# A graph-and-attention layer on one core: the first pass's f16 transposes move from TensorE and ScalarE to a DMA, and VectorE's list is reordered

## What was changed

A DMA from SBUF to SBUF, issued on SyncE's queue, writes `xT` from `x16`. The transposes on TensorE, the copy on ScalarE and the PSUM bank pair between them are gone. TensorE's `h_product` now waits for that DMA, and the DMA waits until the low half is written and until the product that last read this slot of `xT` is done. The stage lists of SyncE, VectorE and ScalarE are reordered; on VectorE `norm` moves from offset 1 at the head of the list to offset 2 near its end, and `low_half` comes first.

```diff
+                def transpose(t):
+                    b = t.slot(R)
+                    sp.wait_ge(x_lo_ok, t.n + 1)
+                    stand_alone(sp)
+                    if t.base >= R:
+                        sp.wait_ge(qk_ps, t.n + 1 - R)
+                    stand_alone(sp)
+                    sp.dma_start_transpose(xT[:, b].rearrange("p a (k n) -> p (a k) n", k=KD),
+                                           x16[:, b].rearrange("p a n -> p (a n)")).then_inc(xT_in[b], 16)
...
-                over_tiles(sp, X, [(3, load), (1, load_targets), (1, store_halves), (0, store)])
+                over_tiles(sp, X, [(1, transpose), (1, store_halves), (3, load), (3, load_targets), (0, store)])
...
-                over_tiles(dve, X, [(1, norm), (-2, totals), (0, find_earlier), (-1, bias_q), (1, low_half),
-                                    (-2, reciprocals), (-1, bias_k), (0, distance_to_spare), (-1, row_max),
-                                    (2, statistics), (0, distance_if_before), (-1, less_max), (-1, column_max),
-                                    (0, target_or_spare), (2, aggregate), (0, self_loop), (0, keep_target),
-                                    (-3, low_q)])
+                over_tiles(dve, X, [(1, low_half), (-1, bias_q), (-2, totals), (-1, bias_k), (-2, reciprocals),
+                                    (-1, row_max), (2, statistics), (-1, less_max), (2, aggregate),
+                                    (-1, column_max), (0, find_earlier), (0, distance_to_spare),
+                                    (0, distance_if_before), (0, self_loop), (0, target_or_spare), (2, norm),
+                                    (0, keep_target), (-3, low_q)])
...
                 def high_half(t):
                     b = t.slot(R)
                     act.wait_ge(xn_ok, t.n + 1)
                     if t.base >= R:
-                        act.wait_ge(xT_ps, t.n + 1 - R)
+                        act.wait_ge(xT_in[b], 16 * t.uses(R))
                         act.wait_ge(x16_out[b], 16 * t.uses(R))
                     nc.scalar.activation(x16[:, b, 0, :], xn[:], ACT.Copy).then_inc(x_hi_ok, 1)
-
-                def transposed(t):
-                    b = t.slot(R)
-                    act.wait_ge(xT_ps, t.n + 1)
-                    if t.base >= R:
-                        act.wait_ge(qk_ps, t.n + 1 - R)
-                    nc.scalar.activation(xT[:, b], ps_x[:, b], ACT.Copy).then_inc(xT_ok, 1)
...
-                over_tiles(act, X, [(1, high_half), (-3, high_q), (0, h_rows), (1, transposed), (-1, exponent)])
+                over_tiles(act, X, [(-3, high_q), (0, h_rows), (-1, exponent), (2, high_half)])
...
                 def h_product(t):
                     b = t.slot(R)
-                    pe.wait_ge(xT_ok, t.n + 1)
+                    pe.wait_ge(xT_in[b], 16 * (t.uses(R) + 1))
...
-                def transposes(t):
-                    b = t.slot(R)
-                    pe.wait_ge(x_lo_ok, t.n + 1)
-                    if t.base >= R:
-                        pe.wait_ge(xT_ok, t.n + 1 - R)
-                    for half in range(2):
-                        for k in range(KD):
-                            cols = slice(k * P, (k + 1) * P)
-                            last = nc.tensor.transpose(ps_x[:, b, half, cols], x16[:, b, half, cols], f.ident16[:])
-                    last.then_inc(xT_ps, 1)
...
-                over_tiles(pe, X, [(0, h_product), (-3, q_transposes), (1, transposes), (0, qk_product)])
+                over_tiles(pe, X, [(0, h_product), (-3, q_transposes), (0, qk_product)])
```

More of the change, by code:

```diff
@@ L442, in first_pass @@
         dinv_rows = m.sb("a_dinv_rows", [P, 1])
-        ps_x = m.ps("ap_x", [P, R, 2, D], F16)
         ps_qk = m.ps("ap_qk", [P, R, D])
@@ L451, in first_pass @@
         x16_out = m.sems("a_x16_out", R)
-        (stats_ok, mv_ok, var_ok, rstd_ok, xn_ok, x_hi_ok, x_lo_ok, xT_ps, xT_ok, qk_ps, h_ps, k_ok, kmax_ok,
+        xT_in = m.sems("a_xT_in", R)
+        (stats_ok, mv_ok, var_ok, rstd_ok, xn_ok, x_hi_ok, x_lo_ok, qk_ps, h_ps, k_ok, kmax_ok,
          q_in_ok, bias_ps, bias_ok, top_ok, less_ok, exp_ok, total_ok, recip_ok, q_ok, q_ps, qT_hi_ok, qT_lo_ok,
@@ L455, in first_pass @@
             m.sem("a_" + n) for n in (
-                "stats_ok", "mv_ok", "var_ok", "rstd_ok", "xn_ok", "x_hi_ok", "x_lo_ok", "xT_ps", "xT_ok",
+                "stats_ok", "mv_ok", "var_ok", "rstd_ok", "xn_ok", "x_hi_ok", "x_lo_ok",
                 "qk_ps", "h_ps", "k_ok", "kmax_ok", "q_in_ok", "bias_ps", "bias_ok", "top_ok", "less_ok",
```

## What the kernel has to compute

```python
xn = _layernorm(x, axis=-1)                      # per row, 512 wide
h  = xn @ W                                      # 512 x 512, for the graph convolution
out = segment_sum(h[src] * norm[:, None], dst)   # with self loops
x_mid = xn @ W_in + b_in
q, k = x_mid @ Wq, x_mid @ Wk                    # 8 heads of 32 columns
q = softmax(q, axis=-1)
k = softmax(k, axis=-2)                          # over all 10000 rows
```

## Where the time went without the edit

| | before |
|---|---|
| measured time | 1136.02 us (1135.9 to 1136.36) |
| profiled execution, its own time | 1137.46 us |
| its span | 1135.6 us |
| PE / DVE / ACT / POOL busy in the span | 91% / 77% / 55% / 49% |
| mean granted TensorE clock | 0.966 |

### Profiler output for the unedited kernel

One profiled execution on the slowest core, in us unless ns is written; L12 is line 12 of the kernel. 1 busy time (PEld: TensorE's weight loads), 2 busy tenths in 40 slices (PEclk: granted clock), 3 DMA queues, 4 the chain that ended last, 5 costly groups with the idle time before them and its releaser, 6 DMA issues. The chain is left out here.

```text
span 1135.6 us, 23910 instructions
## 1 busy us (share of the span) xinstructions
PE 1028.7 (91%) x6213; PEld 582.3 (51%) x6213; DVE 876.1 (77%) x2367; ACT 620.7 (55%) x1289; POOL 552.8 (49%) x983
## 2 busy tenths in 40 slices
PE   4199999999999999995999966899999999999983
PEld 3055555555555555552444433466666666666651
DVE  4579889898898988884445427458989988998987
ACT  2255444455454445543455523577777777777762
POOL 4033332333333333332444431368878887887893
PEclk9599999999999999997999988899999999999998
DMA  3245555555555555543988883213333333333112
GB/s 85 57 172 182 178 181 185 177 186 187 184 176 185 179 178 188 187 148 120 233 235 236 229 160 112 84 57 103 105 103 111 105 110 104 111 111 102 67 63 88
DMA packets 105451, 163.69 MB, mean 144 GB/s; under 512 B 23626, under 2 KB 28793, under 8 KB 105393
## 3 DMA queue, kind: packets, MB, share of 16 engines
q1 hardware_dynamic: 94704, 152.49, 41.8%
q0 software_dynamic: 5120, 10.50, 4.4%
q10 hardware_dynamic: 5568, 0.02, 0.3%
HBM read 75.41 MB, written 87.47 MB: 143 GB/s over the span
## 5 line engine op out<-in xcount | busy, mean ns | idle before, releaser
L747 PE MATMUL ap_h<-w_hi,a_xT 128*128 128x512 f16 x632 | 189.3, 381 | 1.1 <-ACT a_xT L712 1.1
L769 PE MATMUL ap_qk<-w_hi,a_xT 128*128 128x512 f16 x632 | 188.0, 379 | 0.0
L722 ACT ACTIVATE qT_hi<-ap_q 128x256 f32 (+1 forms) x79 | 30.3, 383 | 185.7 <-PE ap_q L781 185.7
L524 POOL TENSOR_TENSOR a_q<-a_q,a_total 128x256 f32<-128x256 f32 x79 | 48.4, 613 | 167.0 <-DVE a_total L625 167.0
L747 PE MATMUL ap_h<-w_lo,a_xT 128*128 128x512 f16 x316 | 120.4, 381 | 0.0
L769 PE MATMUL ap_qk<-w_lo,a_xT 128*128 128x512 f16 x316 | 119.8, 379 | 0.0
L1470 PE MATMUL cp_z<-k_logits 128*128 128x264 f16 x948 | 119.5, 276 | 0.0
L1501 PE MATMUL cp_o<-k_logits 128*128 128x512 f16 x474 | 115.2, 379 | 0.0
L1449 PE MATMUL cp_a<-k_logits,qT_hi 128*128 128x512 f16 x316 | 107.9, 385 | 7.2 <-PEq L1119 7.2
L1743 POOL TENSOR_TENSOR k_logits<-k_logits 128x512 f32<-128x512 f32 x79 | 108.4, 1373 | 1.6 <-ACT c_x L1590 1.5
L999 PE MATMUL bp_g<-b_x,b_k_hi 128*128 128x512 f16 (+1 forms) x316 | 95.9, 385 | 11.3 <-DVE b_k_lo L920 11.3
(11 more groups left out here) (264 smaller groups left out, 2509.0 us busy)
## 6 DMA issues: line engine op xcount, KB each, us to landing
a_x<-in_x SPq DMA_DIRECT2D x78, 256.0 KB, 2.8
x_table<-a_x SPq DMA_DIRECT2D x78, 256.0 KB, 3.0
h_table<-a_h SPq DMA_DIRECT2D x78, 256.0 KB, 2.1
y_table<-a_x SPq DMA_DIRECT2D x78, 256.0 KB, 2.0
b_x<-x_table SPq DMA_DIRECT2D x78, 256.0 KB, 3.9
c_y<-y_table SPq DMA_DIRECT2D x78, 256.0 KB, 2.7
out_x<-k_logits SPq DMA_DIRECT2D x78, 256.0 KB, 2.0
k_logits<-in_L_mix_W_in SPq DMA_DIRECT2D x2, 1024.0 KB, 7.0
```

The lines of the kernel that those rows point to most:

```text
L747: last = nc.tensor.matmul(ps_h[:, b, :], xT[:, b, half, k * P:(k + 1) * P], ws[:, k, D:2 * D], start=(k == 0 and n == 0), stop=(k == KD - ...
L769: last = nc.tensor.matmul(ps_qk[:, b, :], xT[:, b, half, k * P:(k + 1) * P], ws[:, k, 0:D], start=(k == 0 and n == 0), stop=(k == KD - 1 a ...
```

## A guess before measuring

TensorE was taken to bound the first pass, with VectorE setting the pace after the change: 0.3 us x 79 = 24 us saved, less some 2 us of filling, from 1136 us to 1114 us, between 1098 and 1215.

## On the chip

New time over old: 1.0132, so slower.

The changed kernel takes 1150.87 us (median of four runs, 1149.15 to 1153.23) against 1136.19 us before. The ratio is 1.0132, with a 95% interval of 1.0115 to 1.015: it is slower by 14.7 us, where 22 us less had been forecast. The profiled execution took 1153.23 us, with a span of 1151.5 us and a granted TensorE clock of 0.963.

What follows compares the result with a forecast made beforehand.

Steps and rivals of the forecast that it cites:

- What bounds before: First pass before the change: TensorE bounds it, 5.85 us a tile, 0.45 us of it transposes, leaving 5.40 us.
- VectorE as the next limit: VectorE in the first pass: 5.25 us busy plus idle time, about 5.5 to 5.6 us a tile, sets the pace.
- the term for VectorE's idle time: VectorE's new list: an estimated 0.3 us idle a tile where low_half waits for ScalarE's high half.
- its strongest rival: Transposing DMA: tile transfers need 7 us instead of 5.4, TensorE waits for xT, 1227 us; chance of slower 0.40.
- the 2.1 us that had been reckoned free: DMA queues: busy 3.3 us a tile, leaving 2.1 us of a 5.4 us tile for the transpose.
- hid its latency: Transposing DMA: issued once the product two tiles back frees xT, needed 5.4 us later; latency up to that hides.
- the expected gain: Whole kernel: 0.3 us saved a tile over 79 tiles, 24 us, less some 2 us of filling.
- the 36 us that the removal could give: TensorE's eight f16 transposes: 0.45 us a tile over 79 tiles, the most their removal gives.

## Looking back

### Why the prediction was wrong

**The main cause.** The kernel became slower because VectorE, in its reordered list, waited twice a tile for an answer of another engine that too little listed work covers, and so VectorE, not TensorE or the DMA, set the pace. In the changed kernel VectorE is busy 286.05 / 54.8 = 5.22 us a tile and idle 0.80 us: 0.42 us at `low_half` for ScalarE's high half, 0.34 us at `norm` for GpSimd's `rs`, and 0.04 us of the rest. That makes the 6.02 us of a tile, against 5.85 us before, and (6.02 - 5.85) x 79 = 13 us of the measured 14.7 us. The same reordered lists with the transposes left on TensorE gave 1146.64 us (before: about 1136 us) with the same two waits. The DMA transposes with VectorE's and ScalarE's old lists gave 1126.23 us: there the wait for `rs` stayed (0.41 us) and the one for the high half was 0.09 us. So the new order made the wait for the high half, and the wait for `rs` comes in either order once TensorE is quicker than before. Moving `low_half` alone behind two other stages brought the changed kernel from 1150.87 to 1114.95 us.

**What bounds before: right.** The prediction put TensorE at 5.85 us a tile, 0.45 us of it for the transposes, and a floor of 5.40 us without them. With DMA transposes, `low_half` moved behind two stages and `low_q` moved ahead of `norm`, about three tiles in four took 5.39 to 5.40 us.

**VectorE as the next limit: right in kind, wrong in size.** This is the step that failed: the term for VectorE's idle time, put at 0.3 us a tile, measured 0.80 us. The prediction saw that `low_half` would wait for the high half, and guessed 0.3 us for it. It could have been read off the trace before, by setting operation against operation: the high half takes 0.63 us and needs two handoffs, `low_q` takes 0.42 us, and its start overlaps the end of `norm`. In the changed kernel's timeline `norm` starts at 308.12 and `low_half` at 309.36 us, which is 0.55 us of `norm`, 0.63 us of the high half and 0.06 us between them; `low_q` runs from 308.58 to 309.00, and 0.36 us stay empty. The mean over the stretch is 0.42 us. The second wait was overlooked altogether. `norm` needs `rs`, a chain of two operations on GpSimd that starts only after `aggregate`, and between the two VectorE has little more than `self_loop` to do. In the kernel before, a wait of 0.54 us a tile for `h` ahead of `self_loop` gave GpSimd that time; the change takes it away. With 5.22 + 0.80 us in place of 5.25 + 0.3 us the sum gives 6.02 us and a slower kernel; a VectorE idle time above 0.6 us is all it took to change the side. With `low_half` alone moved, VectorE is idle 0.39 us a tile (23.45 / 59.5), near the 0.3 us of the forecast, and the time is 1114.95 us, near its 1114: the term for the idle time is the one that was off.

**The second wait is longer than GpSimd's operation by itself.** The last GpSimd operation of `rs`, one element per partition, takes 0.55 us by itself, and 0.93 to 0.96 us when it starts while `self_loop` is running. These are rows of the changed kernel's timeline, first a tile on which VectorE runs edge stages (`find_earlier` to `keep_target`, every fourth tile) ahead of `self_loop`, so that `rs` ends before `self_loop` starts, and then a tile without them:

```profile
300.66 0.55 POOL L528 TENSOR_TENSOR a_rs<-a_var,mhalf 128x1 f32<-128x1 f32 x1
...
301.40 0.75 DVE L691 SCALAR_TENSOR_TENSOR a_x<-a_h,dinv,a_x 128x512 f32<-128x512 f32 x1
...
312.74 0.74 DVE L691 SCALAR_TENSOR_TENSOR a_x<-a_h,dinv,a_x 128x512 f32<-128x512 f32 x1
312.96 0.94 POOL L528 TENSOR_TENSOR a_rs<-a_var,mhalf 128x1 f32<-128x1 f32 x1
```

The trace of the kernel before showed both already, on a tile where `rs` starts first and on one where `self_loop` does:

```profile
310.14 0.55 POOL L518 TENSOR_TENSOR a_rs<-a_var,mhalf 128x1 f32<-128x1 f32 x1
...
310.40 0.75 DVE L681 SCALAR_TENSOR_TENSOR a_x<-a_h,dinv,a_x 128x512 f32<-128x512 f32 x1 [0.69 <-ACT a_h L731]
...
316.30 0.75 DVE L681 SCALAR_TENSOR_TENSOR a_x<-a_h,dinv,a_x 128x512 f32<-128x512 f32 x1 [0.28 <-ACT a_h L731]
...
316.46 1.01 POOL L518 TENSOR_TENSOR a_rs<-a_var,mhalf 128x1 f32<-128x1 f32 x1
```

With the old lists and DMA transposes it is the first operation of the chain that starts inside `self_loop`: it takes 0.53 us in place of 0.20, and the wait for `rs` is there as well.

The Trainium skill (SBUF — State Buffer, Who interferes with whom) says that a VectorE operation with two SBUF inputs contends with a GpSimd operation that reads SBUF, over a shared port pair that is an exclusive lock. The trace agrees with it where `self_loop`, which has two SBUF inputs, starts first: the GpSimd operation is 0.3 to 0.6 us longer. Where `rs` starts first, neither is longer (0.55 and 0.75 us above), which the lock alone does not explain. No run isolated the port.

**The DMA: the fear was misplaced.** The prediction gave its strongest rival, a transpose so slow that the transfers of a tile need 7 us, 1227 us, and a chance of 0.40 to slower on that account. The direction came true and the mechanism did not. The transpose landed in 3.1 us, and the DMA share in a tile rose from 3.2 us (0.552 x 5.85) to 4.6 us (0.758 x 6.02): 1.3 us, within the 2.1 us that had been reckoned free. With the transposes left out of the loop the changed kernel still took 1145.65 us. The prediction also had the DMA go out as soon as the product two tiles back frees `xT`, a tile of work ahead of its use, and so hid its latency. That was wrong: on one tile of the changed kernel that product ended at 306.71 us, but the DMA went out at 310.19 us, behind the low half, and TensorE did wait. That wait, 24.4 us in 330, was a consequence of the late low half: it fell to 3.9 us when only VectorE's list was changed.

**Where the expected gain went.** It is there once the list is right. DMA transposes with VectorE's and ScalarE's old lists took 1126.23 us (0.9912 of before), and with the new lists and `low_half` moved 1114.95 us (0.9808 of before). That is 21 of the 36 us that the removal could give. Of the rest, some 9 us (0.46 x 79 / 4) lie on every fourth tile: with `low_half` and `low_q` both moved (1118.23 us, 0.9821 of before) about three tiles in four took 5.40 us and the fourth 5.86 us. On that one TensorE waits for a DMA that is issued late, because VectorE had the edge stages from `find_earlier` to `keep_target` to run before its `low_half`. What would win that back was not tried.

### What to carry to other kernels

When a list of an in-order engine is reordered, look at every pair "produces for another engine, needs its answer": the work listed between the two must be at least as long as the other engine's operation and both handoffs, or the difference is idle time in every turn. The limit of such an engine is its busy time plus these gaps, and it is the one to compare with the other engines' times. And when the bottleneck engine is relieved, waits that its pace had covered come to light: read the engine's waits again, not only its busy share. A consumer's long wait for a DMA says little about the DMA until it is known when the DMA was issued.

### What the runs showed of the hardware

- In the changed kernel a DMA transpose of 128 x 1024 f16 from SBUF to SBUF (256 KB) lands in 3.1 us beside four plain transfers a tile, which land in 2.2 to 3.1 us. Its issue holds SyncE's queue for 1.24 us against 0.33 to 0.43 us for a plain one. It brings some 1,040 packets under 512 B a tile (61,231 in 54.8 tiles, against 4,275 in 56.4 tiles before), and takes 1.3 us of the queues (4.6 - 3.2 us a tile, an estimate from the shares) where a plain transfer of 256 KB takes about 3.2 / 4 = 0.8 us.
- The Trainium skill (Advanced Engine Details and Errata, X-Bar Transpose (TRN2)) says that transposing DMAs are as fast as regular ones, at about 90% of a copy's bandwidth. The landing times agree with it; the queue time does not, at about 1.6 times that of a plain transfer, and here the measurement decides.
- GpSimd's one-column operation took 0.55 us alone or when it started first, and 0.93 to 0.96 us in the changed kernel (1.01 us in the kernel before) when it started while a VectorE operation with two SBUF inputs was running. The VectorE operation took its 0.75 us either way.
